# Edge steps of 125 instead of 250 in the count strips of a graph kernel's front

**Profile.** One profiled execution on the slowest core, in us unless ns is written; L12 is line 12 of the kernel. 1 busy time (PEld: TensorE's weight loads), 2 busy tenths in 40 slices (PEclk: granted clock), 3 DMA queues, 4 the chain that ended last, 5 costly groups with the idle time before them and its releaser, 6 DMA issues. The chain is left out here.

```text
span 1527.7 us, 23226 instructions
## 1 busy us (share of the span) xinstructions
PE 1374.9 (90%) x7239; PEld 1102.8 (72%) x7239; DVE 1163.1 (76%) x2437; ACT 441.4 (29%) x1063; POOL 391.5 (26%) x391
## 2 busy tenths in 40 slices
PE   5899978899998789999799999969999998999991
PEld 4567624555555489999799999957989995555550
DVE  9988798889886189997877777773471347888887
ACT  2232202333433111111144554554222211222223
POOL 1000000001000000001467777500001027777740
PEclk9899989999999899999699999979999988999996
DMA  6354401223232497664778988832683458999973
GB/s 234 125 186 154 147 10 46 75 94 98 94 103 76 141 336 207 204 187 122 275 245 297 303 304 302 242 113 61 200 256 105 141 154 304 333 323 333 336 226 101
DMA packets 105815, 289.94 MB, mean 190 GB/s; under 512 B 17853, under 2 KB 47183, under 8 KB 105663
## 3 DMA queue, kind: packets, MB, share of 16 engines
q1 hardware_dynamic: 77551, 149.10, 30.6%
q0 software_dynamic: 28160, 139.52, 27.1%
HBM read 233.77 MB, written 57.14 MB: 190 GB/s over the span
## 5 line engine op out<-in xcount | busy, mean ns | idle before, releaser
L1368 DVE CUSTOM_DVE_ANT_0 fl_early<-masks,fl_gap 125x1250 bf16<-125x1250 f32 x100 | 140.1, 1462 | 22.8 <-DMA masks<-fl_d_k 20.2
L863 PE MATMUL fr_ps<-fr_h,fr_shared 125*125 125x384 f32 x400 | 142.2, 504 | 0.7 <-DVE fr_raw L566 0.7
L817 PE MATMUL fr_ps<-fr_col_hot,fr_row_hot 125*128 x516 | 113.7, 346 | 31.4 <-DVE fr_col_hot L551 26.2
L1633 PE MATMUL fl_ps<-fl_wH,xH 128*125 128x384 f32 x360 | 122.9, 342 | 6.8 <-ACT fl_xs L1248 6.8
L1633 PE MATMUL sl_ps<-sl_wH,xH 128*125 128x386 f32 x360 | 125.4, 348 | 3.7 <-DVE sl_wL L1357 3.7
L1467 DVE TENSOR_TENSOR masks<-masks,fl_ps 125x776 f32 x88 | 84.7, 963 | 57.5 <-PE fl_ps L1677 57.5
L1633 PE MATMUL sl_ps<-sl_wL,xH 128*125 128x386 f32 x360 | 123.6, 343 | 0.0
L1633 PE MATMUL sl_ps<-sl_wH,xL 128*125 128x386 f32 x360 | 123.1, 342 | 0.0
L1633 PE MATMUL fl_ps<-fl_wH,xL 128*125 128x384 f32 x360 | 122.1, 339 | 0.0
L1633 PE MATMUL fl_ps<-fl_wL,xH 128*125 128x384 f32 x360 | 122.1, 339 | 0.0
L1677 PE MATMUL fl_ps<-xH,masks 128*125 128x194 f32 x704 | 120.4, 332 | 0.9 <-ACT masks L1327 0.8
(11 more groups left out here) (275 smaller groups left out, 2776.7 us busy)
## 6 DMA issues: line engine op xcount, KB each, us to landing
fr_raw<-in_w SPq DMA_DIRECT2D x36, 384.0 KB, 5.3
fl_d_xr<-fl_xs SPq DMA_DIRECT2D x60, 169.8 KB
sl_d_xr<-sl_xs SPq DMA_DIRECT2D x60, 168.9 KB
d_gap<-fr_gap SPq DMA_DIRECT2D x30, 312.5 KB, 2.6
fl_gap<-d_gap SPq DMA_DIRECT2D x30, 312.5 KB, 3.4
sl_before<-d_gap SPq DMA_DIRECT2D x30, 312.5 KB, 3.9
d_w1H<-xH SPq DMA_DIRECT2D x18, 384.0 KB, 2.3
d_w1L<-xH SPq DMA_DIRECT2D x18, 384.0 KB, 3.2
```

What stands on the lines that cost most here:

```text
L817: mm = pe.matmul(ps[:, par + h, 0:HC], row_hot[:, bass.ds(slot, 1), s, :].rearrange("p o n -> p (o n)"), col_hot[:, bass.ds(slot * TG + s, ...
L863: mm = pe.matmul(ps[0:P, 6 + hf, 0:FW], A[:, n % 2, j], h0[:, j, hf * FW:(hf + 1) * FW], start=(j == 0), stop=(j == NT - 1))
L1368: v.tensor_tensor_reduce(dump[:, i % 2], krow[h * R + r][0:P], gap_all[0:P, q % GR], 1.0, -3e38, ALU.subtract, ALU.max, mk[:, n, h, r:r + ...
L1633: mm = pe.matmul(ps[0:P, k % 4, 0:WW], a[:, c, j * P:(j + 1) * P], y[:, b % 2, c], start=(c == 0 and q == 0), stop=(c == FC - 1 and q == 2))
```

**Starting point.**

| | before |
|---|---|
| median of 3 runs | 1529.05 us (1527.67 to 1529.27) |
| profiled execution, its own time | 1529.65 us |
| span of the profile | 1527.7 us |
| TensorE matmul busy | 1374.9 us, 90% |
| VectorE busy | 1163.1 us, 76% |
| mean granted TensorE clock | 0.939 |

**Task.**

```python
dst = jnp.minimum((1250 * jax.random.uniform(key, (20000,)) ** 2.0).astype(jnp.int32), 9999)
src, dst = src[argsort(dst)], dst[argsort(dst)]
...
deg = jax.ops.segment_sum(ones, col, num_segments=n)       # col = dst and self loops
norm = dinv[row] * dinv[col]                               # dinv = 1 / sqrt(deg)
out = jax.ops.segment_sum(h[row] * norm[:, None], col, num_segments=n) + b   # h = x @ W
x = _layernorm(x + out)
...                                                        # two attention layers over (src, dst, relation)
```

**Modification.** A step becomes 125 edges (TG = 1) with a ring of eight slots in place of four pairs, so the bytes of the one-hot buffers stay. There are 160 steps; their spans are taken on 80 partitions with two groups each.

```diff
--- before.py
+++ after.py
@@ -36,8 +36,10 @@
 ET = E // P
 
 
-TG = 2
+TG = 1
 NG = E // P // TG
+SP = 80
+SG = NG // SP
 WIN = 25
 NW = N // WIN
 WCOLS = U * WIN
@@ -121,7 +123,7 @@
         DB, LB = 16, 8
         LR = 2
         RG = 6
-        KR = 4
+        KR = 8
         GR = 2
         VR = 3
 
@@ -133,7 +135,7 @@
         key, local, pos, hi, lo = (keys[:, i * ET:(i + 1) * ET] for i in range(5))
         bias = keys[:, 0:D]
         tile = quot[:, 2]
-        span = sb("span", [NG, 2], F32)
+        span = sb("span", [SP, 2, SG], F32)
         spans = sb("spans", [NW, 2, NG], F32)
         step_no = sb("step_no", [NW, 2, NG], F32)
         win_span = sb("win_span", [NW, 2], F32)
@@ -174,8 +176,8 @@
         L0 = NT * ET * 3 // 2
         ids = shared[0:P, L0:L0 + 3 * ET].bitcast(I32).rearrange("p (i t) -> p i t", i=3)
         L1 = L0 + 3 * ET
-        step_dst, step_dstf = shared[0:NG, L1:L1 + TG * P].bitcast(I32), shared[0:NG, L1 + TG * P:L1 + 2 * TG * P]
-        L2 = L1 + 2 * TG * P
+        step_dst, step_dstf = shared[0:SP, L1:L1 + SG * TG * P].bitcast(I32), shared[0:SP, L1 + SG * TG * P:L1 + 2 * SG * TG * P]
+        L2 = L1 + 2 * SG * TG * P
         io_colf = shared[0:P, L2:L2 + WCOLS]
 
 
@@ -303,7 +305,7 @@
                 sp.dma_start(ids[:, i, :], a).then_inc(ids_in, 16)
             for e in range(RG):
                 load(e)
-            sp.dma_start(step_dst, dst.rearrange("(p n) -> p n", p=NG)).then_inc(dst_in, 16)
+            sp.dma_start(step_dst, dst.rearrange("(p n) -> p n", p=SP)).then_inc(dst_in, 16)
             for e in range(RG, NT):
                 load(e)
             sp.dma_start(d_w0, w0).then_inc(w0_copied, 16)
@@ -313,7 +315,7 @@
                   .then_inc(w0_in, 16)
             sp.wait_ge(span_made, 2)
             for m in range(2):
-                sp.dma_start(d_span[m].rearrange("(p o) -> p o", o=1), span[:, m:m + 1]).then_inc(span_out, 16)
+                sp.dma_start(d_span[m].rearrange("(p g) -> p g", g=SG), span[:, m]).then_inc(span_out, 16)
             for i, a in enumerate((q1, k1)):
                 sp.dma_start(qk1[:, :, i, :], a.rearrange("(c p) h -> p c h", p=CH),
                              allow_slow_non_contiguous=True).then_inc(qk1_in, 16)
@@ -491,8 +493,8 @@
                 if b == 1:
                     v.wait_ge(dst_in, 16)
                     link(v.tensor_copy(step_dstf, step_dst))
-                    v.tensor_reduce(span[:, 0:1], step_dstf, AX.X, ALU.min).then_inc(span_made, 1)
-                    v.tensor_reduce(span[:, 1:2], step_dstf, AX.X, ALU.max).then_inc(span_made, 1)
+                    v.tensor_reduce(span[:, 0], step_dstf.rearrange("p (g n) -> p g n", g=SG), AX.X, ALU.min).then_inc(span_made, 1)
+                    v.tensor_reduce(span[:, 1], step_dstf.rearrange("p (g n) -> p g n", g=SG), AX.X, ALU.max).then_inc(span_made, 1)
             link(v.scalar_tensor_tensor(out=key, in0=idf[:, 2], scalar=float(CH), in1=local, op0=ALU.mult, op1=ALU.add))
             link(v.tensor_scalar(key, key, 1.0, None, ALU.add))
             v.scalar_tensor_tensor(out=row_key[:], in0=quot[:, 0], scalar=-float(P), in1=idf[:, 0],
```

**Effect.** The kernel needs nearly the same time, 0.29% more.

| | before | after |
|---|---|---|
| median of 19 runs each | 1529.05 us | 1533.43 us |
| ratio, 95% interval | 1 | 1.0029 (1.0019 to 1.0039) |
| span of the profile | 1527.7 us | 1531.2 us |
| mean granted TensorE clock | 0.939 | 0.921 |

The account below looks back on a forecast made before the run. The prediction took the issue of each pass on TensorE and VectorE as the bound. A first-tile loss of 11 to 17 us, about nothing from later tiles, and reductions under 1 us gave 1529 + 14 = 1543 us, range 1526 to 1561.

Parts of the forecast that it names:

- Steps of 125 make 209 passes of one slot: Count strips of the front: 129 two-slot passes become 160 + 49 = 209 one-slot passes, with 98 fewer matmuls.
- In the first tile a one-slot pass costs about 0.95 us on TensorE and an estimated 0.9 to 1.1 on VectorE, and the loss is 11 to 17 us: First tile's count strips: 29 passes become some 55, 41 us become 52 to 58, a loss that nothing hides.
- ... over eight tiles I count on nothing to a few us either way, since a pass cannot be made much shorter than its issue: Later tiles' count strips: some 10 matmuls fewer a tile gain up to 1.8 us, if VectorE still runs ahead.
- The gain, if any, is the matmuls, 0.18 us each, at most 18 us: Rival, all count strips: issue overlaps engine work, 98 matmuls saved, 18 us, ending at 1511 us; chance of faster 0.16.
- The sum: Whole kernel: 1529 + 14 = 1543 us, range 1526 to 1561; chance of slower 0.75.

**Why the prediction was right in its direction and three times too large.**

The forecast was 1543 us, a loss of 14; measured were 1533.4 us, a loss of 4.4 (ratio 1.0029, 1.0019 to 1.0039). The main cause: half as many edges to a pass means that each slot pays the loop's registers, branch and waits alone. In the first tile's strips, where the loop is all that runs, that cost 11.7 us (46.3 to 57.9); in the later tiles fewer slots more than paid for it, 6.8 us back.

**Steps of 125 make 209 passes of one slot: right.** The profile counts 209 passes, 209 column one-hots, 418 matmuls.

**In the first tile a one-slot pass costs about 0.95 us on TensorE and an estimated 0.9 to 1.1 on VectorE, and the loss is 11 to 17 us: right in the loss, and in the cost for the first strip.** There VectorE begins a pass every 0.945 us, with TensorE at 0.91, where two slots took 1.40 us before. In the tile's other four strips VectorE needs only 0.74 us, less than the estimate, and TensorE sets the pace with 0.87 to 1.04 us. The edge list gives this tile 30 passes of two slots before, 56 of one after: 7% fewer slots at 34% more each (57.9 us over 56 for 46.3 over 60). That the loop's control work is what a pass waits for was tried: with these 56 passes written out with constant bounds, slots and waits, a pass took 0.59 us on both engines and the tile 38.2; with two-slot passes in this tile alone it took 45.2 us and the kernel ran at 0.9908 (0.9887 to 0.9928) of the time before.

**"... over eight tiles I count on nothing to a few us either way, since a pass cannot be made much shorter than its issue": the step that failed.** The later tiles, nine of them, gained 6.8 us, for which the sum held nothing. The issue of a pass, 0.95 us and more, had been read in the first strip, and it is not that long elsewhere: in the later tiles 87 of the 105 passes that follow another of the same strip do so after 0.73 to 0.77 us on VectorE, as they do in the first tile's second strip, so it is not the aggregation that makes them cheap. Nine more follow after 0.59 us, and nine after 0.96 us or more. And the gain was priced by matmuls, where VectorE's one-hots counted. Worked out from VectorE's timeline in these tiles, from each one-hot's start to the next instruction less idle time of over 0.15 us (a few passes are made ahead, in the first tile's stretch, and not counted; the last two columns are a kernel with one-slot passes over the old bounds of 250 edges, and one with two-slot passes over the new bounds of 125):

| | before | after | one-slot, 250 | two-slot, 125 |
|---|---|---|---|---|
| passes | 96 | 147 | 191 | 88 |
| us a pass | 1.13 | 0.70 | 0.73 | 1.13 |
| us in all | 108.4 | 102.4 | 139.5 | 99.2 |
| VectorE's other operations | 113.6 | 110.9 | 106.0 | 111.0 |
| idle time of over 0.15 us | 23.2 | 25.1 | 28.0 | 20.9 |
| time of the later tiles | 245.2 | 238.4 | 273.4 | 231.1 |

A slot costs 0.70 us instead of 0.56, 23% more; but a short strip of two to six steps loses many slots at its borders, 192 to 147, 23% fewer. The products nearly cancel: 6.0 us less on VectorE, 6.8 us less in the tiles. The kernel with one-slot passes over the old bounds shows the price without that saving: every two-slot pass became two, and these tiles took 28.2 us more.

The Trainium skill (Advanced Engine Details and Errata, Sequencer and Instruction Queues) says that the sequencer pushes engine instructions into a queue and executes control instructions itself, and that other engine instructions can be read and queued meanwhile. The trace agrees as far as it goes: the nine passes at 0.59 us, as short as with constants and without idle time, all stand in strips that begin behind an operation of 1.6 us on VectorE; in the passes at 0.74 us the engine idles 0.06 us each. How deep the queue is, no run here shows.

**The gain, if any, is the matmuls, 0.18 us each, at most 18 us: the wrong engine.** Six more matmuls of zeros in each of the 45 later strips cost nothing that can be measured (1.0026 of the time before against 1.0029, with the granted clock of these tiles at 0.95 for 0.92); one more column one-hot in each cost 11.6 us. TensorE's matmul row is busier than VectorE there (213.7 us for 203.8), but TensorE waits for one-hots (19.3 us behind the first tile).

**The sum.** 14 us was booked, all of it for the first tile; 11.7 - 6.8 = 4.9 us was the stage's change in the profile, from its first one-hot to the last strip. The range of 1526 to 1561 us held because it was wide, not because the later tiles were read rightly.

**What the change left on the table.** Step size and slots per pass are two choices. With the new bounds but two-slot passes that may begin at any step of 125 edges, the kernel ran at 0.9934 (0.9911 to 0.9958); with two slots in the first tile and one after it, at 0.9908 (0.9887 to 0.9928). Which of the two is better these intervals leave open.

**What to carry to other kernels.**

A loop pass with register addresses and waits has a price on each engine; read it start to start, with the idle "issue" beside it, in more than one place where the loop stands, because the first can mislead: here the same loop took VectorE 0.945 us a pass in the first strip and 0.74 in the next ones. A change of the step trades that price against fewer steps that straddle a border, so count both for long and for short pieces apart. And before putting a price on saved matmuls, ask which engine waits for which: a few added operations on one engine at a time show it, if the granted clock is read beside them.

**What the runs showed of the hardware.**

The granted clock in the first tile was lower after the change. In 195 to 245 us (columns: stretch, its length, busy us and instructions of PE, PEld, DVE, ACT, POOL, then PEclk, DMA share, GB/s), the kernel before:

```profile
195.00:245.00 50.00, 38.30 (x168) 15.44 (x168) 45.19 (x119) 6.67 (x14) 0.00 (x0) 0.87 0.01 1
```

and after:

```profile
195.00:245.00 50.00, 40.10 (x118) 11.85 (x116) 40.68 (x125) 3.75 (x9) 0.00 (x0) 0.50 0.01 2
```

0.50 is the lower level, 1.2 GHz, throughout these 50 us. TensorE is busier by the row, with fewer matmuls. Yet the lower clock did not lengthen the passes: two matmuls took 0.48 us before the clock fell and 0.79 us after, and TensorE began a pass every 0.92 to 0.93 us before and every 0.87 to 0.92 us right after.

The same one-slot loop cost VectorE more in some strips than in others, with register and branch records of the same length. In the changed kernel the time from the branch to the next record is 135 ns (median) in 46 strips and 225 to 253 ns in the strips 1, 30, 39 and 48. It is the same four strips in the kernel with six more matmuls a strip and in the one with one-slot passes over the old bounds, and the strips 1, 11 and 37 in the kernel with one more one-hot a strip. That points to the place of the loop in the program; what makes those places slow, no run shows.

The first one-hot came between 188.7 and 193.3 us although the code ahead of it is nearly the same in all eight kernels. In 60 to 100 us, where TensorE was busy throughout, the granted clock was 0.97 to 0.98 in the five that came at 190.4 us or earlier and 0.86 to 0.87 in the three that came at 192.3 us or later. So stages were compared from their own start, not by spans.

A compare-and-branch of the loop took 56 ns in VectorE's queue and 208 ns in that of TensorE's weight loads (medians of the changed kernel). The Trainium skill (Advanced Engine Details and Errata, Control Flow Timing) gives about 108 ns and names no engine; here the measurement decides.
